# A decoder layer on one core: feed-forward weights centred by row ahead of their transposition, and no matmul that sums them

**Trace summary.** The page is one execution under the profiler, slowest core; times in us unless marked ns, Lnnn a source line. Parts: engine busy times, 40 slices in busy tenths (PEclk is TensorE's granted clock), DMA queues, the critical chain, the costliest instruction groups (busy, mean ns, idle before and its releaser), DMA issues.

```text
span 297.9 us, 6267 instructions
## 1 busy us (share of the span) xinstructions
PE 264.7 (89%) x2168; PEld 174.3 (59%) x2168; DVE 229.7 (77%) x639; ACT 188.3 (63%) x335; POOL 179.9 (60%) x286
## 2 busy tenths in 40 slices
PE   7999899987889768799996999999999998999990
PEld 7988756533434333265655766666767676655680
DVE  3496898999948995995669997889999974581575
ACT  3327388787853898466447798887876755335631
POOL 8000577855964397999254998999999764130000
PEclk9999999999999997999999999999999999999996
DMA  6992722608797019300000018500000000000001
GB/s 197 360 246 59 118 26 55 107 2 108 181 123 120 1 45 132 38 3 2 1 2 0 1 25 128 64 2 1 2 0 2 1 2 0 2 36 35 2 1 70
DMA packets 17377, 17.16 MB, mean 58 GB/s; under 512 B 2240, under 2 KB 14400, under 8 KB 17344
## 3 DMA queue, kind: packets, MB, share of 16 engines
q1 hardware_dynamic: 15376, 15.64, 27.3%
q10 hardware_dynamic: 1968, 1.12, 1.5%
HBM read 7.05 MB, written 1.05 MB: 27 GB/s over the span
## 4 chain that ended last, share of the span: by engine, by line
PE 63%; DVE 20%; issue 7%; ACT 6%; ACTq 2%; DVEq 1%; POOL 0%; POOLq 0%
PE PT L1336 16%; PE PO L1352 14%; PE PA L1291 7%; DVE mx L1030 4%; DVE SM L1026 4%; PE PS L1383 3%; PE PS L1387 2%; PE PS L1409 2%; PE PA L1294 2%; PE PT L1215 2%; PE PT L1324 2%; ACT QA L734 2%; ACTq L486 2%; PE PM L1371 1%; DVE masks L977 1%
## 5 line engine op out<-in xcount | busy, mean ns | idle before, releaser
L649 POOL TENSOR_SCALAR SM<-SM,mx 128x512 f32<-128x512 f32 x128 | 94.1, 747 | 35.2 <-DVE mx L1026 33.8
L722 ACT ACTIVATE PTs<-PT 128x512 f32<-128x512 f32 x142 | 82.1, 597 | 27.3 <-PE PT L1336 16.2
L1026 DVE CUSTOM_DVE_ANT_0 SM<-PA,maskq 128x512 f32<-128x512 f32 x128 | 83.5, 685 | 15.0 <-PE PA L1291 13.9
L1336 PE MATMUL PT<-ident,SM 128*128 128x128 f32 x512 | 77.7, 276 | 1.5 <-ACT KA L722 1.3
L1336 PEld LDWEIGHTS PT<-ident,SM 128*128 128x128 f32 x512 | 59.8, 141 | 21.6 <-issue 6.7
L1291 PE MATMUL PA<-KA,QA 96*128 96x512 bf16 x128 | 48.4, 382 | 8.7 <-DVE mx L1026 8.5
L1030 DVE TENSOR_REDUCE mx<-PA 128x2 f32<-128x512 f32 x64 | 41.0, 683 | 6.9 <-PE PA L1294 6.6
L1352 PE MATMUL PO<-PTs,V 128*32 128x256 f32 x568 | 38.6, 389 | 2.1 <-ACT QA L734 2.0
L722 ACT ACTIVATE KA<-PT 128x512 f32<-128x512 f32 x50 | 29.3, 598 | 13.4 <-PE PT L1336 13.2
L580 POOL CAST SM<-mx 128x8 bf16<-128x8 f32 x16 | 4.9, 304 | 41.3 <-DVE mx L1030 39.2
L1294 PE MATMUL PA<-KA,QA 96*128 96x256 bf16 x128 | 23.4, 273 | 4.1 <-DVE mx L1030 4.0
(11 more groups left out here) (208 smaller groups left out, 418.8 us busy)
## 6 DMA issues: line engine op xcount, KB each, us to landing
QA<-parts SPq DMA_DIRECT2D x12, 192.0 KB, 6.3
QA<-x SPq DMA_DIRECT2D x12, 128.0 KB, 4.6
KA<-SM SPq DMA_DIRECT2D x6, 256.0 KB, 12.1
xT<-in_x_T SPq DMA_DIRECT2D x2, 512.0 KB, 7.1
SM<-in_wo_T SPq DMA_DIRECT2D x1, 1024.0 KB, 13.1
x<-in_x_tok SPq DMA_DIRECT2D x1, 1024.0 KB, 6.5
SM<-in_wq_T SPq DMA_DIRECT2D x1, 768.0 KB, 9.8
KA<-V SPq DMA_DIRECT2D x12, 64.0 KB, 3.0
```

Of the source, the lines that this page charges most:

```text
L649: nc.gpsimd.tensor_scalar(row, row, -1.0, mx[:, u % MX_RING, n:n + 1], ALU.mult, ALU.add).then_inc(sub_done, 1)
L722: nc.scalar.activation(probs(c)[:, j * 512:(j + 1) * 512], PT[:, (2 * c + j) % T_RING, :], ACT.Exp, scale=-1.0 if layer(u) else 1.0).then_ ...
L1026: vec.tensor_tensor_reduce(SM[:, u % SM_RING, n, :], PA[:, f % A_RING, :], maskq[:, n % QT, :], 1.0, LOWEST, ALU.add, ALU.max, mx[:, u % M ...
L1336: last = nc.tensor.transpose(PT[:, n % T_RING, (i % 4) * P:(i % 4 + 1) * P], SM[:, u % SM_RING, i, k * P:(k + 1) * P], ident[:])
```

**Old kernel.**

| | us |
|---|---|
| median of 3 runs | 299.38 |
| the runs | 298.19, 299.38, 299.58 |
| the profiled execution | 299.73 |
| its span in the trace | 297.9 |

**Task.**

```python
x = _layernorm(x + attention(x, binary q, k, v, o weights))       # layer 1: 32 heads, 8 key heads, 256 keys
x = _layernorm(x + attention(x, ctx_1024, ctx_1024, mask))        # layer 2: 512 keys
x = _layernorm(x + ffn(x))

def ffn(x):                       # threshold 64 on the norm of x; a normalised row has norm sqrt(512)
    w_l = dequant_kbit(qweight, lut4, 4)          # (512 outputs, 512 inputs), 16 values a row
    y_l = jnp.einsum('bsi,oi->bso', x, w_l)
    return jnp.where(mask[..., None], y_h, y_l) + bias

def _layernorm(x, axis=-1, eps=1e-05):
    m = jnp.mean(x, axis=axis, keepdims=True)
    v = jnp.var(x, axis=axis, keepdims=True)
    return (x - m) / jnp.sqrt(v + eps)
```

**Modification.**

1. **Weights centred.** When the seven merges of a block `o` are through, VectorE adds the identity to its diagonal piece (128x128, L1020 of the changed kernel), sums each row over its 512 inputs (L1021) and multiplies by -1/512 (L1022, into `centre`). These three stand in the generator `weights`, ahead of the next merge. ScalarE then adds `centre` to the block, in place (L760, a new side task `centre`). `CENTRE_AT` puts it between the two exponentials of chunks 16.0, 21.2, 25.1 and 28.2. `turn_w` waits for it. One more `next(work)` is given to chunk 28.0, in which the last three instructions run. With rows of zero sum the mean of the input drops out of the product.
2. **Identity matmuls and `sum_w` removed**, with the copy L752.
3. **The end.** L1185 and the first `shift_late` pair (L1073 and L1079 in their first turn) are gone; the bias goes into the pass over each part. In the first turn `late_root` now waits once more, after `var`.
4. **Parts.** Tile 2 stays at 256 + 256 columns, tile 3 becomes 320 + 192 (`LATE_COLS`).
5. **Output.** Tile 2 is written by ScalarE (columns 0 to 383) and VectorE (384 to 511, `Y_SPLIT`), and goes from ScalarE's queue when both are done. Tile 3 is written by VectorE alone, behind its piece of tile 2, and goes from SP.

```diff
+Y_SPLIT = 384
+CENTRE_AT = (first_chunk(L1), first_chunk(L1 + 5) + 2, first_chunk(L1 + 9) + 1, first_chunk(L1 + 12) + 2)
+LATE_COLS = {LATE: (0, 256, 512), LATE + 1: (0, 320, 512)}
...
         side_at(first_chunk(3 * G + 4) + o, "turn_w", o)
-    side_at(first_chunk(3 * G + 6), "sum_w", 0)
+        side_at(CENTRE_AT[o], "centre", o, 0)
...
+    PACE[CENTRE_AT[-1] - 2] += 1
...
@@ SP
-            for t in range(NT - 1):
+            for t in range(LATE):
                 sp.wait_ge(y_ready, t + 1)
                 dma_tile(sp, out[t * P:(t + 1) * P, :], O[:, t, :], y_sent)
+            sp.wait_ge(y_last, 1)
+            dma_tile(sp, out[(NT - 1) * P:NT * P, :], O[:, NT - 1, :], y_sent)
...
@@ ScalarE, side
+                if what == "centre":
+                    act.wait_ge(centre_ready, t + 1)
+                    nc.scalar.activation(w_low[:, t], w_low[:, t], ACT.Identity, bias=centre[:, t:t + 1]).then_inc(centred, 1)
...
-                if what == "sum_w":
-                    nc.scalar.activation(w_sums, PS[:], ACT.Copy).then_inc(ps_free, 1)
...
@@ ScalarE, end
-            nc.scalar.activation(O[:, NT - 1], woT[:, 2 * QT - 1, :], ACT.Identity, scale=root[:, 0, QT - 1:QT],
-                                 bias=shift_late[:, QT - 1:QT]).then_inc(y_last, 1)
-            act.wait_ge(y_last, 1)
-            dma_tile(act, out[(NT - 1) * P:NT * P, :], O[:, NT - 1, :], y_sent)
+            nc.scalar.activation(O[:, LATE, 0:Y_SPLIT], woT[:, QT, 0:Y_SPLIT], ACT.Identity, scale=root[:, 0, 0:1],
+                                 bias=shift_late[:, 0:1]).then_inc(y_part, 1)
+            act.wait_ge(y_part, 2)
+            dma_tile(act, out[LATE * P:(LATE + 1) * P, :], O[:, LATE, :], y_sent)
...
@@ VectorE, weights
                         dve.wait_ge(merged, merges[0])
+                        if merges[0] % (LUT // 2 - 1) == 0:
+                            residual = w_low[:, o, o * P:(o + 1) * P]
+                            link(vec.tensor_tensor(residual, residual, ident[:], ALU.add))
+                            link(vec.tensor_reduce(row_sum[:, o:o + 1], w_low[:, o], AX.X, ALU.add))
+                            vec.tensor_scalar(centre[:, o:o + 1], row_sum[:, o:o + 1], -1.0 / D, None, ALU.mult).then_inc(centre_ready, 1)
...
@@ VectorE, late_root
-                vec.tensor_scalar(var[:], mv[:, :, 1], -shrink ** 2, -EPS * shrink ** 2, ALU.mult, ALU.add)
-                link(vec.tensor_scalar(shift_late[:], mv[:, :, 0], -shrink, None, ALU.mult))
+                link(vec.tensor_scalar(var[:], mv[:, :, 1], -shrink ** 2, -EPS * shrink ** 2, ALU.mult, ALU.add))
+                if turn:
+                    link(vec.tensor_scalar(shift_late[:], mv[:, :, 0], -shrink, None, ALU.mult))
...
-            link(late_root(0, SHRINK))
-            for n in range(QT):
-                ins = vec.scalar_tensor_tensor(out=late[QT + n], in0=w_sums, scalar=shift_late[:, n:n + 1], in1=biasb[:],
-                                               op0=ALU.mult, op1=ALU.add)
-            link(ins)
+            late_root(0, SHRINK)
...
-                    cols = slice(half * S, (half + 1) * S)
+                    cols = slice(*LATE_COLS[LATE + n][half:half + 2])
...
-                                                  in1=row[:, cols], op0=ALU.mult, op1=ALU.add))
+                                                  in1=biasb[:, cols], op0=ALU.mult, op1=ALU.add))
...
-            vec.tensor_scalar(O[:, LATE], late[QT], mv[:, 0, 0:1], root[:, 0, 0:1], ALU.subtract, ALU.mult).then_inc(y_ready, 1)
+            vec.tensor_scalar(O[:, LATE, Y_SPLIT:D], late[QT][:, Y_SPLIT:D], mv[:, 0, 0:1], root[:, 0, 0:1],
+                              ALU.subtract, ALU.mult).then_inc(y_part, 1)
+            vec.tensor_scalar(O[:, NT - 1], late[2 * QT - 1], mv[:, 1, 0:1], root[:, 0, 1:2], ALU.subtract, ALU.mult).then_inc(y_last, 1)
...
@@ TensorE, side
                 if what == "turn_w":
                     pe.wait_ge(merged, (LUT // 2 - 1) * DT)
+                    pe.wait_ge(centred, t + 1)
...
-                elif what == "turn_w":
-                    for i in range(DT):
-                        mm(bank[:, i * P:(i + 1) * P], w_low[:, t, i * P:(i + 1) * P], ident[:],
-                           start=(i == 0), stop=(i == DT - 1), is_transpose=True)
-                    last = mm(bank[:, t * P:(t + 1) * P], ident[:], ident[:], start=False, stop=True, skip_group_check=True)
-                elif what == "sum_w":
-                    pe.wait_ge(ps_free, PS_USE[("turn_w", DT - 1)] + 1)
-                    for i in range(DT):
-                        last = mm(bank, ones[:], w_lowT[:, i, :], start=(i == 0), stop=(i == DT - 1))
```

26 lines of the change are left out of this document (16 added, 10 removed).

**Forecast.** TensorE was taken as the bound from about unit 17 on, VectorE ahead of unit 16 and at the end. -3.65 - 0.74 + 1.12 + 0.37 - 1.17 = -4.07 gave 295.3 us against the median of 299.38; range 294.1 to 298.1.

**After the run.** Change in run time: -0.8%.

The changed kernel takes **297.58 us** (median of 19 executions, 296.09 to 299.08); the kernel before took 299.67 beside it (298.07 to 300.96). The ratio is 0.992, with a 95% interval of 0.990 to 0.994. So 2.1 us were won where 4.1 were forecast: under 1%, and clear of no change. The profiled execution took 297.65, its span is 295.8 us and its mean granted clock 0.978; before, these were 299.73, 297.9 and 0.987.

The account below looks back on a forecast made before the run.

Parts of the forecast that it names:

- sum_w and its copy: Behind unit 29's product: removing the four matmuls and ScalarE's copy wins 3.65 us, bounds -3.0 and -3.7.
- the rival that it was half hidden: Behind unit 29's product: something else soon holds the stretch, only about 2 of 3.65 us won; 297.0, chance 0.05.
- Unit 28, identities and block 3's centring: Unit 28: four identity matmuls gone, ScalarE's centring of 0.70 us partly in the way; -0.74 us together.
- VectorE's set at 119.5: Three VectorE instructions ahead of the 8th merge, uncovered, delay unit 16: +1.12 us, bounds +1.0 and +1.5.
- a rival that excludes the forecast: At unit 16's start: TensorE waits more, its clock falls for 4 us, 2 us lost; 297.3, chance 0.06.
- The text's own sign, a clock under 1.00 from 118 on: From 118 us on: a granted clock under 1.00 would show the forecast wrong.
- The set at 174.5: Ahead of the 15th merge: VectorE's waits cover the set; 0, at worst +0.6 us.
- The set at 207.3: Ahead of the 22nd merge: VectorE's idle 0.99 against the set's 1.12; 0, at worst +0.8 us.
- ScalarE's centrings: Blocks 0 to 2: 0 at chunk 16.0, +0.37 us at 21.2 from a later exponential, 0 at 25.1.
- The end: Last microseconds: -1.06 from the parts, +0.03 for a wait, -0.14 from ScalarE's shorter write; -1.17 us together.
- That the late gaps do not cover: Sets at 174.5 and 207.3 and centring at 25.1 cost in full, 2.6 us lost; 297.9, chance 0.18.
- GpSimd did not become the bound: Rival at the four sets: the additions hold GpSimd by 1.03 us each until it bounds; 301.6, chance 0.07.

Follow-up runs that it names:

- e8: Changed kernel with sets behind merges 14, 18, 21, 28, centrings in chunks 26.0, 27.0, 27.0, 28.2 and the kernel before's way out: 294.18 us.
- e10: e8 with block 2's set behind merge 24 in place of 21: 295.20 us, ratio 0.983 to the kernel before.
- e4: Changed kernel with sets of blocks 0 and 1 behind merges 16 and 17, their centrings in chunks 23.0 and 24.0: 296.68 us.
- e11: e8 with 128 of tile 3's columns written by VectorE, the other 384 by ScalarE: 295.01 us, ratio 0.983 to the kernel before.

**Why the prediction came out as it did.**

The direction was right and 297.58 lies in the range, but the likeliest value was 2.3 too low. It lies in the range because the upper end was set by the clock and by gaps that do not cover; of both a part came true. By its own steps:

- **sum_w and its copy**: -3.65 forecast, -3.47 between the marks, 3.48 when put back. Right, and the rival that it was half hidden falls. The 0.18 between them is the first exponential: it was taken 0.51 behind the transpositions and comes 0.69 behind them.
- **Unit 28, identities and block 3's centring**: -0.74 forecast, -0.80 found. The centring takes 0.71, where 0.70 was taken between 0.60 and 0.80. The Trainium skill's 0.28 + 0.833 ns a column for an activation with a column bias ("ScalarE: Activation LUTs", What ACT_TABLE_LOAD costs) gives 0.71 as well; the trace agrees.

```profile
L760 ACT ACTIVATE xT<-xT,centre x4: 711/712/713, 131.5 to 247.3; 128x512 f32<-128x512 f32 x4
```

- **VectorE's set at 119.5**: +1.12 forecast, 1.1 found. The size is right by luck: the set took 1.38, and the merge behind it was 0.25 shorter. And the step stopped there. It had said that the score matmul comes later, and did not ask what TensorE's longer wait (1.84 and not 0.72) does to TensorE. The clock stood in the prediction as a rival that excludes the forecast, with 0.06, and came true **beside** it, at 1.0 and not 2.0 us. Two errors are in that: a rival that adds to the forecast was treated as an alternative, and its chance was set low although the clock was 0.51 a few microseconds ahead of the same place. That low place was put down to waits for transfers; the trace has TensorE wait for ScalarE ahead of it, 0.72 and 0.92 us, that is for another engine, as at 119 us. (Such waits do not always bring a low clock: e8 has the same two and none.) The text's own sign, a clock under 1.00 from 118 on, appeared.
- **The set at 174.5**: 0 forecast, 0.02 found.
- **The set at 207.3**: 0 forecast, 0.43 found. The sum set a slack of 0.99 against 1.12 and took nothing for the rest. Both numbers were off: the slack was 1.17 (0.18 more at 210.26), and the set was 1.43 long, since its addition took 0.60 instead of 0.29. But the waits covered it all the same. What failed is that only VectorE's idle time was weighed: the loss lies in steps behind the set that became longer beside GpSimd (e10). That VectorE's own instructions could be held by GpSimd stood in the prediction only as a bound at 119.5. The addition, over the four places it read:

```profile
L1020 DVE TENSOR_TENSOR xT<-xT,ident x4: 284/568/605, 119.4 to 244.1; 128x128 f32<-128x128 f32 x4
```

- **ScalarE's centrings**: +0.37 at 21.2 forecast, 0.38 found and gone when moved; 0 at 25.1, 0 found.
- **The end**: -1.17 forecast, -0.68 found. The parts are as worked out (-0.97 to the aggregation, -1.03 forecast). What failed is the way out: -0.14 was taken for the shorter write on ScalarE (0.10 measured), as if the last issue set the end. The first does, it came 0.26 later (2.41 behind the aggregation and not 2.15), and +0.29 came of it. And of the 0.68 up to 0.37 may be the one execution of the kernel before.
- **The rivals.** That the late gaps do not cover came true in one of three places, with 0.43 and not for want of idle time. GpSimd did not become the bound: it is busy 18.4 of 20 us from 200 to 220 (19.3 before). VectorE's steps beside it grew longer instead. By the Trainium skill's rule that transpositions are no activity ("TensorE: Matmul & The Clock Gate", Part 4: PE-mode transpose) the clock would be low in the last units, and the forecast 298.9. The clock reads 1.00 from 260 to 281 without `sum_w`, with transpositions and narrow products there, so here the rule did not decide.

**What to carry to other kernels.**

When work is put on an engine that another one waits for, ask what the longer wait does to the waiting engine: here 1.1 us on VectorE cost 2.1, since TensorE's clock fell too, and the same work behind merge 14, some 55 us later, cost nothing. Slack counts only where it stands behind the added work and before the next engine needs its result (e4). Where the slack covers the work, the work can still cost by what it changes beside it: find the instruction at which the lost time first shows, before a sum that comes out right is believed. Here 1.43 - 0.99 gives the lost 0.44, and it is not the cause. Where two transfers share the way out, as here, start one as early as possible rather than both at once.

**What was not expected of the hardware.**

- The granted clock differs between executions of the same code. Over 15 executions of the kernel before, beside the first experiments, a mean clock of 0.993 went with 298.3 to 299.2 us and one of 0.975 or 0.976 with 301.8; the traces give 0.8 us for the low place at 112 to 116, 1.0 for that from 122 on, and 1.7 for one that e11 has at 90 to 96 (12.74 between two marks that stand 11.05 apart in all others). That is most of the 3 us by which executions of one kernel differ here.
- VectorE's addition of two operands of 128x128 from SBUF takes 0.28 or up to 0.61. At 176.54 in the changed kernel it takes 0.60, while GpSimd runs a clamp from 176.23 to 177.00:

```profile
176.23 0.77 POOL L647 TENSOR_SCALAR wqT<-wqT,clamp_high,clamp_low 128x512 f32<-128x512 f32 x1
```

```profile
176.54 0.60 DVE L1020 TENSOR_TENSOR xT<-xT,ident 128x128 f32<-128x128 f32 x1
```

It ends 0.14 behind the clamp, as though it had waited for it. The slow ones at 119.40 and 209.74 end 0.14 behind an instruction of GpSimd as well. The one at 244.14 takes 0.28 although GpSimd runs an instruction beside it, from 243.86 to 244.90. So being beside one another is not enough, and that a wait for GpSimd is the cause was not tried by itself.
